# An audio tower layer on eight cores: the copy of time-major k moves to VectorE, and TensorE starts with 14 fillers

## The edit

The copy `ktm` is taken out of ScalarE's step `ktm` and put into VectorE's step of the same name, which lies between its q products (end of step `qk`) and its clip (step `cum`). The fillers before the first product go from 24 to 14. The fillers ahead of other steps are dealt out anew, and the order of steps is changed on all four engines; the first changes on TensorE are that the fold of weights comes ahead of chunk 0's convolution (`0w0` in place of `00w`), and that the two chunks' following steps are interleaved otherwise. No other computation changes.

```diff
--- before.py
+++ after.py
@@ -93,18 +93,18 @@
          "h0 h1 h2 h3 shared cnt e0 e1 e2 e3 e4 e5").split()
 
 ORDERS = dict(
-    PE="00w101010011010010100010010100010001011001011010100111001110000011111101110101111",
-    ACT="00101010011010010100010001100010000101010110111000101101010010111011111011010111",
-    DVE="w0w00101101w10ww00w11010w000010001100w0w10000w1w1100101101011101100110001111101110011011011",
-    POOL="00010111010100w00100000w1100w10100w01000w0101ww1w000101101110111111110010101001101101111",
+    PE="0w0101010011010010001100010100010001011001011010100111001110000011111101111001111",
+    ACT="00100111001010010010100010001001010001101010110001101101100010111011111100110111",
+    DVE="w0110000wwww110w00111010w000w0100100101100000ww1100101w011111100100100100111111110010101111",
+    POOL="00110001w0w10011001w0010111001w0101w0w01w01010101011w00110101000101011011011010011001111",
 )
 
 
 
 BUSY = 256
 FILLS = [
-    dict(compress=24, conv=2, y=6, ff1=3, pool=1, hn=4, v=7, ktm=9, s0=3, t2=1, out=5),
-    dict(ff1=7, z=5, pool=21, ln3=1, hn=7, out=3, gate=4, h1=1, e5=4),
+    dict(compress=14, y=10, ff1=2, pool=1, hn=9, v=7, ktm=1, cum=7, t2=1, out=2),
+    dict(compress=2, ff1=7, z=4, pool=27, ln3=3, hn=9, out=2, gate=2, e5=4),
 ]
 FREE_BANK = dict(compress=2, conv=1, y=0, ff1=1, z=0, pool=1, ln3=1, hn=0, v=3, qk=3, ktm=1, cum=2, s0=3,
                  t1=3, t2=3, at=3, out=3, f=2, gate=2, h0=2, h1=1, cnt=1, e0=1, e1=2, e2=2, e3=2, e4=2, e5=2)
@@ -795,8 +795,6 @@
                 for a in range(GH // 2, GH):
                     A(q_own[c][:, a, :], q[c][:, :], ACT.Identity, scale=w("own", a, a + 1)).then_inc(s["own_ready"], 1)
                 yield "qk"
-                act.wait_ge(s["pe_ktm"], 1)
-                A(ktm[c][:, :, :], tiled(bank(c, 1, 0, WIDE)), ACT.Identity).then_inc(s["ktm_ready"], 1)
                 yield "ktm"
                 act.wait_ge(s["cum_clipped"], 1)
                 A(vd[c][:, :, :, HD], cum[c][:, :, :], ACT.Exp, scale=-1.0).then_inc(s["dk_ready"], 1)
@@ -1013,6 +1011,8 @@
                     V.tensor_scalar(q_own[c][:, a, :], q[c][:, :], w("own", a, a + 1), None,
                                     ALU.mult).then_inc(s["own_ready"], 1)
                 yield "qk"
+                dve.wait_ge(s["pe_ktm"], 1)
+                V.tensor_copy(ktm[c][:, :, :], tiled(bank(c, 1, 0, WIDE))).then_inc(s["ktm_ready"], 1)
                 yield "ktm"
                 dve.wait_ge(s["pe_cum"], 1)
                 V.tensor_scalar(cum[c][:, :, :], tiled(bank(c, 1, WIDE, WIDE + TILES * HEADS)), 50.0, -50.0, ALU.min,
```

## The computation

```python
# 1. convolution block
h = silu(conv1d(xT, w_compress) + b)             # 128 -> 64 channels
h = silu(conv1d(h, w_main, padding=1) + b)       # width 3
y = layer_norm(conv1d(h, w_expand) + b + x) * g + b
y = layer_norm(gelu(y @ ff1.T + b) @ ff2.T + b + y) * g + b
h = max over 3 neighbouring tokens of y          # 748 tokens
# 2. linear attention with decay, 8 heads of 16
q, k, v = split(norm(h) @ qkv_w.T + qkv_b)
q, k = (elu(q) + 1) / 4, elu(k) + 1
cum = clip(cumsum(log(0.9 + 0.1 * sigmoid(norm(h) @ decay_w.T + decay_b))), -50, 50)
kd, qd = k * exp(-cum), q * exp(cum)
out = (qd . cumsum(kd x v)) / (qd . cumsum(kd) + 1e-6)
h = h + rms_norm(out @ out_w.T + out_b) * scale
# 3. feed-forward with a shared expert and 2 of 4 routed experts in one of 2 groups
f = layer_norm(norm(h))
out = h + swiglu(f @ shared_in.T) @ shared_out.T + sum of chosen experts(swiglu(f @ expert_in.T))
```

## Baseline

| what | value |
|---|---|
| time, median of 3 runs | 99.41 us (99.38 to 99.44) |
| the profiled execution's own time | 99.63 us |
| its span, slowest core | 97.8 us (all cores 96.4 to 97.8) |
| busy share TensorE / VectorE / ScalarE / GpSimd | 93% / 60% / 51% / 36% |
| share of the chain that ended last: TensorE / ScalarE / VectorE | 77% / 10% / 7% |
| of the chain: fillers at the front (L404) / other fillers (L390) | 5.4% / 4.6% |
| in the chain after compress: residual L427 / conv L465 and L467 / fold L397 | 0.67 / 0.48 + 0.47 / 0.58 us |
| granted clock of TensorE, all 40 slices | 9 tenths or more |

### Profiler output for the unedited kernel

The page is one execution under the profiler, slowest core; times in us unless marked ns, Lnnn a source line. Parts: engine busy times, 40 slices in busy tenths (PEclk is TensorE's granted clock), DMA queues, the critical chain, the costliest instruction groups (busy, mean ns, idle before and its releaser), DMA issues.

```text
span 97.8 us, 1779 instructions; the slowest of 8 cores (96.4 to 97.8 us)
## 1 busy us (share of the span) xinstructions
PE 90.8 (93%) x624; PEld 70.2 (72%) x624; DVE 58.6 (60%) x189; ACT 49.9 (51%) x153; POOL 35.2 (36%) x63
## 2 busy tenths in 40 slices
PE   6999998999798999999987999999999999999950
PEld 4736776877686966479643598989778889888740
DVE  4500222677597585697699875893834867643281
ACT  5005769465937803176256458266561699044400
POOL 4700032317403390037430041343204296609950
PEclk9999999999999999999999999999999999999999
DMA  1989830000000000000000000000000000000021
GB/s 21 248 189 319 276 161 7 0 0 0 0 0 7 0 7 0 0 0 0 0 0 7 0 0 0 0 0 7 0 3 0 0 3 27 7 27 0 0 69 34
DMA packets 1750, 3.47 MB, mean 35 GB/s; under 512 B 333, under 2 KB 1483, under 8 KB 1613
## 3 DMA queue, kind: packets, MB, share of 16 engines
q1 hardware_dynamic: 1597, 3.31, 12.2%
q10 hardware_dynamic: 144, 0.04, 0.2%
HBM read 2.97 MB, written 0.38 MB: 34 GB/s over the span
## 4 chain that ended last, share of the span: by engine, by line
PE 77%; ACT 10%; DVE 7%; issue 2%; POOL 1%; DVEq 0%; ACTq 0%
PE PS L571 6%; PE PS L715 6%; PE PS L404 5%; PE PS L717 5%; PE PS L716 5%; PE PS L390 5%; PE PS L666 3%; PE PS L592 3%; PE PS L685 3%; PE PS L667 3%; PE PS L416 2%; PE PS L671 2%; PE PS L611 2%; ACT squares L738 2%; PE PS L427 2%; PE PS L541 2%
## 5 line engine op out<-in xcount | busy, mean ns | idle before, releaser
L390 PE MATMUL PS<-busy 128*128 128x256 f32 x72 | 12.8, 302 | 0.0
L335 POOL TENSOR_TENSOR rstd<-var,weights 128x3 f32<-128x3 f32 x6 | 5.4, 893 | 18.2 <-ACT squares L738 18.2
L390 PEld LDWEIGHTS PS<-busy 128*128 128x128 f32 x72 | 9.8, 189 | 2.3 <-issue 1.9
L326 POOL TENSOR_TENSOR w_lo<-split_staged,w_hi 128x384 fp32r<-128x384 f32 x8 | 8.2, 1036 | 8.2 <-DVE w_hi L953 8.2
L715 PE MATMUL PS<-w_hi,h_hi 128*128 128x512 f32 (+1 forms) x26 | 10.1, 387 | 0.0
L717 PE MATMUL PS<-w_hi,h_lo 128*128 128x512 f32 (+1 forms) x26 | 9.8, 377 | 0.0
L716 PE MATMUL PS<-w_lo,h_hi 128*128 128x512 f32 (+1 forms) x26 | 9.7, 375 | 0.0
L883 ACT ACTIVATE scores<-PS,comb 128x128 f32<-128x128 f32 x20 | 5.7, 370 | 6.2 <-PE PS L717 6.2
L571 PE MATMUL PS<-q_own,k 64*128 64x512 f32 x24 | 7.8, 639 | 1.0 <-DVE scores L1035 1.0
L1035 DVE TENSOR_TENSOR scores<-PS,weights 128x512 f32<-128x512 f32 x12 | 7.7, 680 | 1.2 <-PE PS L571 1.2
L1177 DVE SCALAR_TENSOR_TENSOR held<-PS,comb,held 128x128 f32<-128x128 f32 x12 | 4.2, 347 | 5.8 <-PE PS L717 5.8
(11 more groups left out here) (211 smaller groups left out, 220.2 us busy)
## 6 DMA issues: line engine op xcount, KB each, us to landing
split_staged<-wsplit SPq DMA_DIRECT2D x1, 1536.0 KB, 10.3
weights<-wpack SPq DMA_DIRECT2D x1, 705.0 KB, 8.6
out<-held SPq DMA_DIRECT2D x4, 64.0 KB
weights<-wpack SPq DMA_DIRECT2D x1, 225.0 KB, 4.1
x<-x_cm SPq DMA_DIRECT2D x1, 192.5 KB, 3.3
x<-x_cm SPq DMA_DIRECT2D x1, 183.5 KB, 4.8
out<-held SPq DMA_DIRECT2D x1, 63.0 KB
out<-held SPq DMA_DIRECT2D x1, 55.0 KB
```

What stands on the lines that cost most here:

```text
L326: TT(w_lo[:, cols], staged[:, cols], w_hi[:, cols].bitcast(F32), ALU.subtract).then_inc(w_low, 1)
L390: mm(PS[:, CB * c + FREE_BANK[name], 0:BUSY], busy[:, 0:D], busy[:, :], start=True, stop=True)
```

## On the chip

The kernel now needs 0.77% more time.

| what | before | after |
|---|---|---|
| median of 6 runs on one chip | 99.35 us | 100.19 us |
| ratio | | 1.0077, 95% interval 1.0055 to 1.0100 |
| profiled execution: its time / its span | 99.63 / 97.8 us | 100.22 / 98.4 us |
| spans of its 8 cores | 96.4 to 97.8 us | 95.7 to 98.4 us |
| median core's span | 97.15 us | 96.3 us |

The kernel became slower by 0.8%. The medians hold one run of the changed kernel at 104.43 us, in which a single core took 102.7 us; the ratio leaves it out. In the profiled execution cores 0 to 7 spanned 98.4, 95.8, 96.1, 96.5, 95.7, 96.0, 96.6 and 96.5 us, at mean granted clocks of 0.993 to 1.000.

What follows compares the result with a forecast made beforehand. The prediction took TensorE's 24 fillers to bound the front and the wait for k's copy to bound the later stretch: 99.4 - 1.3 (front) + 0.4 (later copy) = 98.5 us, range 97.4 to 100.1 us.

Steps and rivals of the forecast that it cites:

- The fillers, not the load, hold the start by about 1.8 us: At the front: 24 fillers hold compress until 6.06 us; with 14 it can start near 4.2 us, as weights land earlier.
- 0.5 us goes back to the clock, 1.3 us stays: At the front: started earlier, both halves of compress run at the low level, costing 0.5 us; about 1.3 us gain remains.
- strongest way to slower: Pauses around compress keep TensorE at 1.2 GHz through residual, conv, fold: 2.2 us become 4.4; about 100.5 us; slower 0.24.
- The copy costs 0.3 to 0.5 us: At k's copy: VectorE ends it near 33.4 us, ScalarE 32.86 us; clip and first attention tile slip 0.3 to 0.5 us.
- Reordered queues and fillers: zero: Reordered queues and shifted fillers: could not be priced, taken as zero, with 0.5 us either way.

## Review

### Why the prediction was wrong

**The direction and size.** The forecast was faster, from 99.4 to 98.5 us; measured was slower, from 99.35 to 100.19 us, a ratio of 1.0077. The time also lies just outside the stated range.

**The main cause is TensorE's clock level on the slowest core.** With 14 fillers TensorE falls idle until the first weights land. On some cores that pause leaves the array at 1.2 GHz long after the others have 2.4 GHz: in the profile the slowest core paused 0.76 us, stayed low until about 10.2 us, and its chunk 1 started compress at 10.60 us instead of 9.78 us on the slowest core before. Behind that point all eight cores of both kernels take 87.8 to 88.1 us, so the loss arises ahead of it. Seven of eight cores gained, the median core 0.85 us (97.15 to 96.3 us), but the time is that of the slowest of eight, and each compared run had at least one core at 98.1 us or more. It was shown from both sides: the 24 fillers back in the changed kernel gave 99.25 us against 99.29 us before; 14 fillers in the kernel before gave a late core of 98.1 us or more in every run; 19 fillers, which leave next to no pause, gave 98.74 us (ratio 0.9934) with no core over 97.0 us in three runs of four (in the fourth one die had a lower granted clock throughout). The length of the pause goes with it. In the four profiled kernels with 14 fillers, six cores that were still low when compress began had paused 0.54 to 1.31 us, and they rose at 8.2 us or later; ten that had paused 0.17 to 0.36 us rose by about 6.7 us.

One of the five compared runs may be slow in another way. In the run of 99.87 us the slowest core (98.1 us) has a mean granted clock of 0.983, which one profiled core has too, of the kernel with 14 fillers and the copy back on ScalarE; that core rose early, paused again at 16 us, and fell back to the low level for about 3 us (last section).

**"The fillers, not the load, hold the start by about 1.8 us": right as far as it went.** Over the eight cores compress started at 3.85 to 4.68 us instead of 5.08 to 5.99 us. The front did have something to give: 19 fillers took 0.55 us of it (99.29 to 98.74 us).

**"0.5 us goes back to the clock, 1.3 us stays": this is the step that failed.** It charged only compress with the low level and nothing behind it, as if the rise would follow compress however early compress began and whatever pause stood before it. It also reasoned from one core. On the slowest core fold, residual and convolution ran low as well: 1.05 + 1.28 + 0.84 + 0.84 = 4.0 us against 0.58 + 0.67 + 0.48 + 0.47 = 2.2 us, 1.8 us lost, on top of some 0.4 us on compress (1.56 us from its start to the next step, before 1.16 us); the earlier start had given 1.3 us. The prediction's strongest way to slower named just this mechanism, with 100.5 us and chance 0.24 for slower in all. What it left out was the weighing over eight cores: three others in the profile had pauses of 0.24 to 0.44 us and one of 0.85 us, all without harm, and one late core is enough.

The Trainium skill (TensorE: Matmul & The Clock Gate, section What's actually happening) says that "the default state is throttled, and activity releases the throttle", and that the window in which the hardware watches TensorE's activity is not reset when a kernel starts. The traces agree: within one run of the kernel before, one core's 24 fillers took 4.37 us, partly at the high level, and on another all 24 ran low (5.28 us) and the level rose only at about 6.7 us.

**"The copy costs 0.3 to 0.5 us": it cost next to nothing where it was looked for, and under the new orders its move gains.** The term took VectorE's q products, which stand ahead of the copy, at 1.25 us, and ScalarE's order as it was. Under the new orders the q products take 0.74 us. Counted from the start of k's transposes, the copy then ends after 1.14 us instead of 1.08 us, the clip starts after 1.85 us instead of 1.80 us, and the first scores after 1.74 us instead of 2.14 us, the last because TensorE has fewer other products in between. The longer q products before ran beside a GpSimd subtraction, which the new orders put elsewhere; that this is why they were longer is argued from the traces, not tested. With 24 fillers, the copy put back on ScalarE made the kernel 0.66 us slower (99.98 us; ratios 1.0059 against 0.9992), since it then waits behind chunk 1's squares (its start is 33.09 us in place of 32.35 us). The copy's move is a repair of what the new order of ScalarE would cost; its price under the old orders, which the term was for, was not run.

**"Reordered queues and fillers: zero": right in the sum only.** Orders and later fillers alone cost 0.59% (ratio 1.0059), the copy's move gives it back, and the two together come to 0.9992 (0.9979 to 1.0004). So the terms behind the front cancel, and the 0.8 us come from the 14 fillers at the front.

### What to carry to other kernels

Fillers that warm TensorE must last until the real work's data has landed on the slowest core, not on the median one: five fillers more (14 to 19) turned +0.8% into -0.7%. Nineteen may still be too few on some runs: they end at 4.99 us at the latest, and in one profile of another kernel the first weights let compress start only at 5.24 us. When the metric is the slowest of eight cores, list every core's span and the moment at which matmul durations halve before pricing a change at the front; a better median core is no gain. And when orders and a moved instruction come together, price the instruction under the new order: there the copy's move was worth 0.66 us, and orders and copy together nothing.

### What the runs showed of the hardware that was not expected

A pause of 0.54 to 1.31 us behind the fillers went with a rise to 2.4 GHz at 8.2 us or later on all six profiled cores that were still low when compress began; without such a pause the latest rise seen was about 6.7 us. Five cores with pauses of 0.40 to 0.85 us were untouched, as their first compress product was already fast: core 2 of the changed kernel waited 0.85 us, yet that product took 0.51 us. Ten still-low cores with pauses of 0.17 to 0.36 us rose by that time too; none paused between 0.36 and 0.54 us, so where the harm begins stays open.

Once missed, the rise can stay away under unbroken work. With the copy on ScalarE and 14 fillers, one core of the profiled run (span 103.5 us) paused 0.54 us, was then busy without a gap, and was still at the low level at 14.95 us:

```profile
4.46 0.87 PE L448 MATMUL PS<-x,weights 128*64 128x384 f32 x1 [0.54 <-DMA weights<-wpack]
10.67 0.87 PE L448 MATMUL PS<-x,weights 128*64 128x366 f32 x1
14.95 0.91 PE L465 MATMUL PS<-conv_in,weights 128*64 128x174 f32 x4
```

It rose at about 20 us. No profiled run with 19 or 24 fillers showed this; why one core rises at 10 us and another at 20 us stays open.

A core can also be late in a second way. In the same execution core 2 had the high level from about 4.6 us and started chunk 1's compress first of all eight, at 7.66 us, yet it spanned 98.9 us. It had come so early that VectorE waited 1.38 us for a later load of weights; TensorE then paused 1.08 us behind VectorE, and about a microsecond after that pause its granted clock fell to half:

```profile
17.11 0.55 PE L416 MATMUL PS<-weights,normed 128*128 128x128 f32 x3 [1.08 <-DVE normed L968]
```

TensorE in stretches of 1 us (from, to, length, busy, instructions, granted clock, DMA share, GB/s):

```profile
17.00:18.00 1.00, 0.89 (x8) 1.00 0.00 0
18.00:19.00 1.00, 1.00 (x7) 0.52 0.00 0
21.00:22.00 1.00, 1.00 (x9) 0.78 0.00 0
```

Core 3 paused 0.95 us at the same place and kept its clock. The fall lowers core 2's mean granted clock to 0.983. Seven of that kernel's twelve runs and one of the changed kernel's six have a core with 0.983, each at 98.1 us or more; none of the runs with 19 or 24 fillers has one.

VectorE's q products on SBUF data have a median of 0.41 us, but one of the four took 0.92 us in the kernel before, beside a GpSimd subtraction of 1.00 us that began at 31.34 us, 0.30 us ahead of it. In the changed kernel the longest took 0.77 us, again beside such a subtraction (44.47 to 45.48 us). The Trainium skill (SBUF — State Buffer, section Who interferes with whom) says that such operations can take a port pair shared with GpSimd and that the later one then fully blocks; the traces agree with it, though no run here took the subtraction away alone.
